# VectorE's late products take their C rows from SBUF, and SyncE's loads are reordered, in a selective-scan and mixture-of-experts layer

### What is the reference?

```
x = x + layernorm(scan_layer(layernorm(x)))
x = x + layernorm(experts(layernorm(x)))

scan_layer(z): xn = rmsnorm(z);  delta_lo, B, C = split(xn @ x_proj.T)        # 8, 64 and 64 columns
             dt = softplus(delta_lo @ dt_proj.T + bias);  A = -exp(A_log)
             per chunk of 64 tokens, from a zero state, for each token:
               h = exp(dt * A) * h + dt * B * xn                             # 128 channels x 64 states
               y = sum over the 64 states of h * C
             return (y + z * D) @ out_proj.T
experts(x):   gate = softmax(x @ w_gate.T); the two best of 8 experts are kept with their scores
             y_e = gelu(x @ W1[e] + b1[e]) @ W2[e] + b2[e];  return sum of gate_e * y_e
```

### What does the change do?

From step 41 on, DVE's product reads C from `c_wide` in SBUF, as POOL's does, and PE makes no C row for it: 12 matmuls are gone and 12 loads of 256 KB are added. For this, C of the second half is stored in DRAM for all four chunks and not for two. A ring place of `c_wide` is now freed by the product of either engine. The weight loads are reordered on SP's queue: up weights of experts 0 to 3 come at the start, 4 to 7 and down weights 6 and 7 during the first half, down weights 4 and 5 ahead of the store of the second half's C, and 0 to 3 where all eight stood.

```diff
@@ -72,6 +72,10 @@
 POOL_BEFORE = [sum(POOL_MADE[:i]) for i in range(STEPS + 1)]
 DVE_BEFORE = [i - POOL_BEFORE[i] for i in range(STEPS + 1)]
 
+
+WIDE_FROM = 41
+WIDE_STEPS = [i for i in range(STEPS) if POOL_MADE[i] or i >= WIDE_FROM]
+
 BY_POOL = [h > 0 and g > 0 and w % 2 > 0 for h, g, w in ORDER]
 ADDS_BEFORE = [sum(BY_POOL[:i]) for i in range(STEPS)]
 
@@ -166,7 +170,7 @@
     out_dram = out.rearrange("(j p) d -> p j d", p=P)
 
     c_dram = nc.dram_tensor("c_parts_dram", [PARTS, STATE, TOK], BF16, kind="Internal").ap()
-    c_full_dram = nc.dram_tensor("c_full_dram", [C_COPIES, HALVES * TCHUNKS * STATE + GROUP, CHUNK], F32, kind="Internal").ap()
+    c_full_dram = nc.dram_tensor("c_full_dram", [C_COPIES, (HALVES - 1) * HCHUNKS * STATE + TCHUNKS * STATE + GROUP, CHUNK], F32, kind="Internal").ap()
 
     with ExitStack() as ctx:
         def sb(name, shape, dt=F32):
@@ -309,7 +313,7 @@
         ffn_loaded = sem("ffn_loaded")
         c_stored = sem("c_stored")
         c_full_ready = sem("c_full_ready")
-        c_full_stored = [sem(f"c_full_stored{n}") for n in range(HALVES * TCHUNKS)]
+        c_full_stored = [sem(f"c_full_stored{n}") for n in range(HALVES * HCHUNKS)]
         c_wide_loaded = [sem(f"c_wide_loaded{n}") for n in range(C_RING)]
         made_ready = sem("made_ready")
         whole_made = sem("whole_made")
@@ -472,9 +476,21 @@
         def u_bank(h, w):
             return (h_bank[0], (h_bank[1], prep)[h])[w % 2]
 
+        def first_wide(h, w):
+
+            return next(p for p, i in enumerate(WIDE_STEPS) if ORDER[i][0] == h and ORDER[i][2] == w)
+
+        def wide_of(i):
+            return c_wide[:, WIDE_STEPS.index(i) % C_RING, :, :]
+
+        def wait_wide(eng, i):
+
+            n, ring = divmod(WIDE_STEPS.index(i), C_RING)
+            eng.wait_ge(c_wide_loaded[ring], 16 * (n + 1))
+
         def c_slot(h, w):
 
-            return h * TCHUNKS + w // 2
+            return TCHUNKS + w if h else w // 2
 
         def fold_tail(eng_ops, eng, j):
 
@@ -496,6 +512,8 @@
             sp.dma_start(early[:, :], early_in).then_inc(early_loaded, 16)
             sp.dma_start(low[:, :], low_in).then_inc(low_loaded, 16)
             sp.dma_start(late[:, :], late_in).then_inc(late_loaded, 16)
+            for e in range(4):
+                sp.dma_start(w_up[:, e, :], W1[e]).then_inc(ffn_loaded, 16)
 
             def store_c(h):
 
@@ -515,7 +533,7 @@
             def store_c_full(h):
 
                 sp.wait_ge(c_full_ready, h + 1)
-                for w in range(0, HCHUNKS, 2):
+                for w in range(0, HCHUNKS, 1 if h else 2):
                     at, slot = h * HTOK + w * CHUNK, c_slot(h, w)
                     part = c_full[:, at:at + CHUNK].rearrange("n (r t) -> n r t", r=1)
                     sp.dma_start(c_full_dram[:, slot * STATE:(slot + 1) * STATE, :].rearrange("r n t -> n r t"),
@@ -523,11 +541,11 @@
 
             def widen_c(p):
 
-                h, g, w = ORDER[POOL_STEPS[p]]
+                h, g, w = ORDER[WIDE_STEPS[p]]
                 slot = c_slot(h, w)
                 if p >= C_RING:
-                    sp.wait_ge(made_ready, p - C_RING + 1)
-                if g == 0:
+                    wait_product(sp, WIDE_STEPS[p - C_RING])
+                if p == first_wide(h, w):
                     sp.wait_ge(c_full_stored[slot], 16)
                 rows = c_full_dram[:, slot * STATE + g * GROUP:slot * STATE + (g + 1) * GROUP, :].rearrange("r n t -> r (n t)")
                 sp.dma_start(c_wide[:, p % C_RING, :, :].rearrange("p n t -> p (n t)"),
@@ -565,10 +583,11 @@
                 if m % 4 == 3:
                     widen_c(5 + m // 4)
             for n in range(2):
-                load_up(2 * n)
-                load_up(2 * n + 1)
+                load_up(4 + 2 * n)
+                load_up(5 + 2 * n)
                 widen_c(7 + n)
-            load_up(4)
+            load_down(6)
+            load_down(7)
             widen_c(9)
             store_c(1)
             sp.dma_start(b_down[:, :], b_down_in).then_inc(ffn_loaded, 16)
@@ -582,18 +601,20 @@
                 spread(1, 0, m)
                 if m % 4 == 3:
                     widen_c(12 + m // 4)
-            load_up(5)
-            load_up(6)
-            load_up(7)
+            sp.wait_ge(b_turned, 2 * HALVES)
+            load_down(4)
+            load_down(5)
             store_c_full(1)
             widen_c(14)
 
             sp.wait_ge(u_turned, CHUNKS)
 
-            for e in range(EXPERTS):
+            for e in range(4):
                 load_down(e)
                 if e % 2 == 1:
                     widen_c(15 + e // 2)
+            widen_c(17)
+            widen_c(18)
 
             sp.wait_ge(drive_shown, last_use(0, 1) + 1)
             widen_c(19)
@@ -601,7 +622,7 @@
                 spread(1, 1, m)
                 if m % 4 == 3:
                     widen_c(20 + m // 4)
-            for p in range(22, len(POOL_STEPS)):
+            for p in range(22, len(WIDE_STEPS)):
                 widen_c(p)
 
             for j in range(TILES):
@@ -695,12 +716,11 @@
 
             def make_term(i):
 
-                p = POOL_BEFORE[i]
                 pool.wait_ge(scanned, i + 1)
-                pool.wait_ge(c_wide_loaded[p % C_RING], 16 * (p // C_RING + 1))
+                wait_wide(pool, i)
                 wait_term_free(pool, i)
                 made = nc.gpsimd.tensor_tensor(term_of(i), state[:, i % STATE_RING, :].rearrange("p (n t) -> p n t", t=CHUNK),
-                                               c_wide[:, p % C_RING, :, :], ALU.mult)
+                                               wide_of(i), ALU.mult)
                 if HALVED[i]:
                     made.then_inc(whole_made, 1)
                     pool.wait_ge(whole_made, sum(HALVED[:i]) + 1)
@@ -1227,7 +1247,7 @@
                     sum_term(i - SUM_LAG)
                 if i in STAY_WARM:
                     stay_warm(STAY_WARM[i][0])
-                if i < STEPS and not POOL_MADE[i]:
+                if i < WIDE_FROM and not POOL_MADE[i]:
                     show_c(i)
                 if i in STAY_WARM:
                     stay_warm(STAY_WARM[i][1])
@@ -1387,13 +1407,20 @@
             def product(i):
                 h, g, w = ORDER[i]
 
-                dve.wait_ge(c_shown, DVE_BEFORE[i] + 1)
+                if i < WIDE_FROM:
+                    dve.wait_ge(c_shown, DVE_BEFORE[i] + 1)
+                else:
+                    wait_wide(dve, i)
                 dve.wait_ge(scanned, i + 1)
                 if h > 0 and g == 0:
                     to = y_acc[:, :, w * CHUNK:(w + 1) * CHUNK].rearrange("p n (b t) -> p n b t", t=BLOCK)
                 else:
                     wait_term_free(dve, i)
                     to = term_of(i).rearrange("p n (b t) -> p n b t", t=BLOCK)
+                if i >= WIDE_FROM:
+                    nc.vector.tensor_tensor(to, state[:, i % STATE_RING, :].rearrange("p (n b t) -> p n b t", n=GROUP, b=CBLOCKS),
+                                            wide_of(i).rearrange("p n (b t) -> p n b t", t=BLOCK), ALU.mult).then_inc(term_ready, 1)
+                    return
                 to = to.rearrange("p n b (m u) -> p n b m u", u=2)
                 nc.vector.tensor_tensor(to, state[:, i % STATE_RING, :].rearrange("p (n b m u) -> p n b m u", n=GROUP, b=CBLOCKS, u=2),
                                         c_rows[0][:, :].rearrange("p (n b u m) -> p n b m u", n=GROUP, b=CBLOCKS, u=2),
```

### What did one profiled run look like?

How to read it: one execution, slowest core, us unless ns; L and a number is a source line. 1 busy time by engine, 2 the same in 40 slices (tenths; PEclk the granted TensorE clock), 3 DMA queues, 4 the chain that set the end, 5 groups by cost and what they waited for, 6 DMA issues and landing times.

```text
span 182.3 us, 3772 instructions; the slowest of 8 cores (178.0 to 182.3 us)
## 1 busy us (share of the span) xinstructions
PE 158.6 (87%) x1279; PEld 134.1 (74%) x1281; DVE 134.7 (74%) x267; ACT 110.7 (61%) x286; POOL 100.3 (55%) x109
## 2 busy tenths in 40 slices
PE   5569589999989972997699999899999999999990
PEld 1335459889878752864579978789988999999990
DVE  5568668999989984494989899999999834332123
ACT  7179992999999996901334333253525468768550
POOL 8720226677667714453886869979599803212001
PEclk9996858999999999579999999999999999999999
DMA  5107563389353979999023122132000000000000
GB/s 84 40 14 169 113 120 80 101 222 265 114 108 91 259 158 218 231 216 221 28 70 106 58 59 61 58 83 93 0 14 5 0 0 16 4 0 0 18 0 14
DMA packets 20522, 16.01 MB, mean 88 GB/s; under 512 B 9224, under 2 KB 15000, under 8 KB 20504
## 3 DMA queue, kind: packets, MB, share of 16 engines
q1 hardware_dynamic: 20504, 15.78, 36.8%
HBM read 13.35 MB, written 1.51 MB: 82 GB/s over the span
## 4 chain that ended last, share of the span: by engine, by line
PE 34%; DMA 17%; ACT 13%; issue 12%; DVE 12%; POOL 6%; SPq 4%; POOLq 0%; DVEq 0%; ACTq 0%
ACT decay L837 8%; PE y_bank L1173 8%; PE h_bank L1157 8%; DVE state L1383 7%; DMA w_down<-in_W 6%; DMA c_sb<-c_parts_dram 3%; DMA c_wide<-c_full_dram 3%; PE c_rows L1093 3%; POOL term L702 3%; PE drive L1052 3%; DMA c_parts_dram<-cb_part 3%; DVE term L1398 2%; PE c_rows L1069 2%; PE drive L1173 2%; DMA low<-in_low 2%
## 5 line engine op out<-in xcount | busy, mean ns | idle before, releaser
L1383 DVE TENSOR_TENSOR_SCAN state<-decay,drive 128x512 f32<-128x512 f32 x64 | 76.4, 1211 | 8.4 <-ACT decay L837 3.2
L702 POOL TENSOR_TENSOR term<-state,c_wide 128x512 f32<-128x512 f32 x32 | 40.8, 1275 | 35.3 <-DVE state L1383 24.8
L876 ACT ACTIVATE hidden<-h_bank,late 128x128 f32<-128x128 f32 x96 | 30.0, 364 | 43.5 <-PE h_bank L1157 43.4
L837 ACT ACTIVATE decay<-delta,a_neg 128x252 f32<-128x252 f32 (+1 forms) x88 | 45.3, 607 | 1.9 <-DVE state L1383 1.9
L1157 PE MATMUL h_bank<-z2T,w_up 128*128 128x128 f32 x192 | 31.2, 285 | 1.6 <-DMA w_down<-in_W 1.3
L1052 PE MATMUL drive<-b_spread,u_rows 128*128 128x128 bf16 x256 | 26.2, 227 | 4.6 <-DVE state L1383 3.1
L1052 PEld LDWEIGHTS drive<-b_spread,u_rows 128*128 128x128 bf16 x256 | 18.2, 102 | 11.9 <-issue 6.4
L1157 PEld LDWEIGHTS h_bank<-z2T,w_up 128*128 128x128 f32 x192 | 25.3, 191 | 2.2 <-DMA w_down<-in_W 1.5
L1173 PE MATMUL y_bank<-w_down,hidden 128*128 128x128 f32 x192 | 25.7, 277 | 0.6 <-DVE ffn_acc L1458 0.6
L1173 PEld LDWEIGHTS y_bank<-w_down,hidden 128*128 128x128 f32 x192 | 23.3, 192 | 1.2 <-issue 1.0
L1093 PE MATMUL y_bank<-term,early 128*128 128x128 f32 x112 | 17.8, 304 | 3.4 <-POOL term L708 3.2
(11 more groups left out here) (184 smaller groups left out, 203.0 us busy)
## 6 DMA issues: line engine op xcount, KB each, us to landing
c_wide<-c_full_dram SPq DMA_DIRECT2D x32, 256.0 KB, 4.5
w_up<-in_W SPq DMA_DIRECT2D x8, 256.0 KB
w_down<-in_W SPq DMA_DIRECT2D x8, 256.0 KB
c_full_dram<-hidden SPq DMA_DIRECT2D x4, 256.0 KB, 4.5
b_spread<-b_rep SPq DMA_DIRECT2D x24, 32.0 KB, 2.7
x_in<-in_x SPq DMA_DIRECT2D x2, 128.0 KB, 3.0
out<-z_tok SPq DMA_DIRECT2D x4, 64.0 KB, 1.5
c_parts_dram<-cb_part SPq DMA_DIRECT2D x2, 96.0 KB, 6.4
```

The costliest lines, as they stand in the source:

```text
L702: made = nc.gpsimd.tensor_tensor(term_of(i), state[:, i % STATE_RING, :].rearrange("p (n t) -> p n t", t=CHUNK), c_wide[:, p % C_RING, :, ...
L837: nc.scalar.activation(decay[:, slots, :, n, 1:CHUNK], steps.rearrange("p (h w t) -> p h w t", w=HCHUNKS, t=CHUNK)[:, :, :, 1:CHUNK], ACT. ...
L876: nc.scalar.activation(hidden[:, unit % HIDDEN_RING, :], up_bank(unit)[:, 0:P], ACT.Gelu, bias=b_up[:, e, k:k + 1]).then_inc(hidden_ready, 1)
L1383: nc.vector.tensor_tensor_scan(state[:, i % STATE_RING, :], decay[:, decay_slot(h, g), w, :, :].rearrange("p n t -> p (n t)"), drive[i % 2 ...
```

### What were the times without the change?

| What | us |
|---|---|
| Measured time, median of 3 (lowest, highest) | 184.47 (184.42, 186.16) |
| The profiled execution: its own time | 184.09 |
| The same: span of its slowest core | 182.3 |
| PE busy in that span | 158.6 (87%) |
| DVE busy | 134.7 (74%) |
| ACT busy | 110.7 (61%) |
| POOL busy | 100.3 (55%) |
| `c_rows` matmuls (L1069), 32 | 12.7, 398 ns each |
| The 12 of them after 95 us (steps 41 to 63) | 4.6, 385 ns each |
| DVE's products (L1398), the 30 into `term` | 20.1, 671 ns each |
| POOL's products (L702), 32 | 40.8, 1275 ns each |
| POOL's adds into `y_acc` (L719), 14 | 17.7, 1266 ns each |

### What was expected?

Late in steps 41 to 63 PE and VectorE were both taken as full, the longer one setting the end. The sum was 184.5 + 10.8 - 3 = 192.3 us; predicted 192.0 us, range 186.5 to 196.5.

### Faster or slower?

Change in run time: +6.5%.

The change makes the kernel slower: the median is 196.38 us (195.06 to 197.62, 6 runs) against 185.18 us (184.39 to 186.36, 6 runs) before, a ratio of 1.0649 with a 95% interval of 1.0604 to 1.0694, about 12 us. (Some executions of any kernel fall in a slower state of the chip; every ratio here leaves them out, and so this one is not the quotient of the two medians.) The profiled execution took 195.06 us, and the span of its slowest core is 193.1 us against 182.3 us.

A forecast was written before the change was run, and what follows sets the result against it.

The forecast's parts named there:

- VectorE's product waits for POOL's: Steps 41 to 63: a VectorE product from SBUF starting just behind POOL's waits it out; 0.9 us over 12 products, 10.8 us.
- The order decides who waits: Steps 41 to 63: `add_expert` between scan and product lets POOL's product start first in most pairs; no size of its own.
- PE's relief: Steps 41 to 63: 12 C row matmuls, 4.6 us, leave PE; VectorE is as full, so 1 us of gain.
- "2 us" of gain from the reordered loads: Before the first expert: PE's 1.3 us wait for down weights should go, with a little that hangs on it; 2 us gain.
- no price for the larger store: Same stretch as the reordered loads: the larger C store works against their gain; no size given.

### Why was the prediction right on the direction and wrong on a part of the size?

The prediction was 192.0 us (its terms add up to 192.3), with slower by over 1% at 0.87; the kernel took 196.38 us, near the upper end of the range of 186.5 to 196.5, with two of its six runs above it. The forecast step was 7.5 us and the measured one about 12 us. Most of it, 9.8 us, comes from VectorE's products, which wait for GpSimd's (POOL's); about 3 us comes from a larger store of C, where the prediction had counted a gain. Point by point:

- **Main cause: VectorE's product waits for POOL's. Right, and shown.** The prediction said that a VectorE product with both inputs in SBUF waits out a POOL product that starts just ahead of it, and put 10.8 us on 12 products. In the trace after, the 11 products into `term` take 1672 ns on average and not 665; ten of them start some 0.08 us behind a POOL product that reads SBUF, and take 1.73 us. The 12 products together are about 11 us longer than before, so that term was well sized. With only the second operand of these products taken from PSUM again, and all loads and the missing C rows left as changed, the product took 0.68 us, the scans 41 to 63 took 41.5 us in place of 51.1, and the kernel 186.16 us in place of 196.38. That is 9.5 us of the stage, near the 10.8 us forecast. One reading in it was loose: the price was taken from `zn_tok`, which the prediction counted among the instructions with two SBUF inputs, but `zn_tok` reads one 128x128 tile and two columns of scalars. That a product would wait as it does was an analogy, which came true. The trace before held a closer row: `chosen`, a VectorE instruction with two 128x8 tiles in SBUF as inputs, takes 0.77 us beside a POOL add of 0.72 us, and 0.23 us at its three other places.
- **The order decides who waits. Right.** The prediction named `add_expert`, which stands between scan and product, as what lets POOL start first. With the product put ahead of it, all else as changed, the kernel took 189.42 us; most of VectorE's products took 0.67 us, and the POOL products behind them up to 1.63 us in place of 1.27. The Trainium skill, "SBUF — State Buffer", section "Who interferes with whom", says that a VectorE instruction with two SBUF inputs contends with a GpSimd one that reads SBUF, and that issue order decides who blocks. The trace agrees: 1.73 us for VectorE's product where POOL is first, 0.67 us where VectorE is.
- **PE's relief is worth only 1 us. Right, as far as tried.** The prediction counted 1 us for the 12 matmuls of 385 ns, 4.6 us, that left PE, as VectorE was as full as PE. With VectorE's operand in PSUM again, scans 41 to 63 took 42.61 - 41.54 = 1.1 us less than before, on all eight cores alike. This is the relief less what the 12 added loads cost there; no run has the one without the other.
- **The failed step: "2 us" of gain from the reordered loads, and no price for the larger store.** Together they cost about 3 us. The prediction did say that the larger store of C works against the gain, but gave it no price. The kernel before with only that store enlarged to four chunks took 186.59 us, ratio 1.0158, 2.9 us more: the tile of C that POOL needs for step 28 is queued behind 1 MB of stores and not 0.5 MB, is issued 3.1 us later, and POOL's wait grows from 5.1 us to 7.2 us on the slowest core. The row of that 5.1 us wait stood in the trace before, at the very place where the store was to double. The gain itself did not come either. With the weight loads alone reordered in the kernel before, the 1.3 us that PE waits for down weights went, but the time stayed the same: ratio 1.0025 (0.9984 to 1.0066), which leaves room for 0.3 us of gain and not for 2 us. Why is open. So this term was 5 us off, and the main one, 1 us too high, hid a part of it.

By the ratios, in hundredths of the time before: of the 6.5 measured, the operand in SBUF is 5.3, and the changed kernel without it stands at 1.2. Measured apart, the parts of that 1.2 are the store 1.6, the order of the weights 0.3 (not told from none), and the 1.1 us of the stage, minus 0.6; together 1.3.

### What carries over to other kernels?

Before moving an operand of VectorE from PSUM to SBUF, look at what GpSimd does at that moment: a two-input product from SBUF that starts behind a GpSimd product waits it out, here 1 us on each of ten products. The relief of a full PE is worth little where another engine is as full: here 1.1 us of 4.6. If the operand has to be in SBUF, put the instruction where VectorE starts first, and let the engine with slack wait: here that brought back 6.6 us of 9.8. And when a store or load grows, price it at the wait that stands right behind it on the queue, not by the bytes alone.

### What did the runs show of the hardware?

- A waiting VectorE product slips in between two GpSimd instructions: in after it ran between POOL's product, ended at 103.46, and POOL's halving add, which then took 1.05 us in place of 0.73. It is the same at each of the five places where the halving add follows a held product. So the wait was one POOL instruction and not two, though the second stood ready behind it.
- POOL's power of 128x8 elements (L684 before, L705 after) has two inputs in SBUF and takes 1.65 us by the trace, but did not hold VectorE up. In after it runs from 120.97 to 122.62, and VectorE's product at 122.33 took 0.67 us. The product seems to have held POOL up instead: POOL's next instruction, at 122.70, took 0.37 us and not 0.20, and ended 0.07 us behind it. In the kernel before, `chosen` at 158.77 ran within such a power, at 158.40 to 160.06, and took 0.23 us, while at 114.41 it took 0.77 us and ended with a POOL add, though by the records that add started 0.02 us behind it. The Trainium skill, "SBUF — State Buffer", section "SBUF: two separate sides", says that the one that starts first has the pair of ports that the two engines share for the whole instruction. By these records the power had not; spans on POOL are rough, and no run here was made to settle it.

```profile
114.41 0.77 DVE L1440 SCALAR_TENSOR_TENSOR chosen<-places,gate_place,first 128x8 f32<-128x8 f32 x1
...
158.77 0.23 DVE L1440 SCALAR_TENSOR_TENSOR chosen<-places,gate_place,first 128x8 f32<-128x8 f32 x1
...
114.43 0.72 POOL L483 TENSOR_TENSOR y_acc<-y_acc 128x256 f32<-128x256 f32 x1
```
- 12 more loads of 256 KB into SBUF beside the stage cost it nothing that can be seen: with the operand in PSUM, scans 41 to 63 took 41.54 us with these loads and without the C rows on PE, and 42.61 us the other way round.
- With the longer wait ahead of step 31 goes a longer stretch of low clock. These are windows of 4 us, two of before and then four of after, with the granted clock as the third number from the end:

```profile
72.00:76.00 4.00, 4.00 (x24) 3.27 (x24) 2.65 (x3) 2.86 (x8) 1.99 (x2) 0.60 1.14 212
76.00:80.00 4.00, 3.84 (x21) 3.51 (x21) 2.80 (x8) 1.70 (x3) 1.81 (x2) 0.54 1.18 216
```

```profile
68.00:72.00 4.00, 0.08 (x2) 0.00 (x0) 1.04 (x2) 2.11 (x6) 0.00 (x0) 1.00 0.77 164
72.00:76.00 4.00, 0.65 (x3) 0.65 (x4) 0.60 (x1) 0.00 (x0) 1.98 (x2) 0.60 1.08 251
76.00:80.00 4.00, 4.00 (x20) 3.21 (x20) 1.77 (x3) 3.32 (x9) 2.00 (x2) 0.50 0.97 226
80.00:84.00 4.00, 3.84 (x26) 3.50 (x25) 2.83 (x7) 1.25 (x1) 1.72 (x2) 0.62 0.36 113
```

In after PE did almost nothing from 68 to 76 us (0.08 and 0.65 us). In the second half of that the granted clock was 0.60 on average, then 0.50 of full speed, the lower of its two levels (1.2 GHz of 2.4), for 4 us, and 0.62 on average in the next 4. With only the two levels that makes an estimated 10 us at the lower one, against 7 us in before, whose windows on either side show 1.00. What this alone costs was not measured.
